# Attention over eight images: on ACT, the high half of a raw softmax tile moves behind the next exponential

### Which function is being tuned?

```python
def layer0(x):                       # 8 heads, ch = 64
    qkv = einsum('oc,bct->bot', qkv_w, group_norm(x)) + qkv_b
    q, k, v = split(qkv.reshape(B * 8, 3 * 64, T), 3, axis=1)
    w = softmax(einsum('bct,bcs->bts', q * scale, k * scale), axis=-1)
    a = einsum('bts,bcs->bct', w, v)
    return x + einsum('oc,bct->bot', proj_w, a.reshape(B, C, T)) + proj_b

def layer1(x):                       # one head of 512 channels
    hn = group_norm(x); q, k, v = conv1x1(hn, ...)
    attn = softmax(einsum('bci,bcj->bij', q, k) * 512 ** -0.5, axis=-1)
    return x + conv1x1(einsum('bcj,bij->bci', v, attn), proj_w, proj_b)
```

### What was edited?

On ACT the high half of the unit one slot back is issued behind this slot's exponential for every unit. VectorE, GpSimd, the DMA queues and TensorE keep their order and their waits.

```diff
                 for b, s in ALL_SLOTS:
                     prepare(b, s)
-                    back = earlier(b, s, 1)
-                    if back in UNIT_NO and not normed(*unit_at(*back)):
-                        split_hi(UNIT_NO[back], *unit_at(*back))
                     if (b, s) in UNIT_NO:
                         exponentials(UNIT_NO[(b, s)], *unit_at(b, s))
-                    if back in UNIT_NO and normed(*unit_at(*back)):
+                    back = earlier(b, s, 1)
+                    if back in UNIT_NO:
                         split_hi(UNIT_NO[back], *unit_at(*back))
```

### Where does the old version spend its time?

One profiled execution on the slowest core, in us unless ns is written; L12 is line 12 of the kernel. 1 busy time (PEld: TensorE's weight loads), 2 busy tenths in 40 slices (PEclk: granted clock), 3 DMA queues, 4 the chain that ended last, 5 costly groups with the idle time before them and its releaser, 6 DMA issues.

```text
span 2798.4 us, 60084 instructions
## 1 busy us (share of the span) xinstructions
PE 2588.9 (93%) x24704; PEld 1592.1 (57%) x24704; DVE 1850.2 (66%) x3455; ACT 1836.6 (66%) x2585; POOL 1238.0 (44%) x893
## 2 busy tenths in 40 slices
PE   7689699999999999999999999999999999999798
PEld 5355354566546665565645665466655666467446
DVE  4478568675777757676677767676676766776424
ACT  2567578666775768656785668766686667766341
POOL 2412665245631656236651556316552366414330
PEclk9879799999999999999999999999999999999899
DMA  8888697788867897788876988778977899678603
GB/s 192 115 170 174 128 207 147 133 175 169 167 140 158 158 191 143 146 162 172 179 148 132 175 176 158 139 155 172 180 150 136 162 178 177 133 128 152 163 16 76
DMA packets 1329505, 429.05 MB, mean 153 GB/s; under 512 B 1254352, under 2 KB 1302608, under 8 KB 1325776
## 3 DMA queue, kind: packets, MB, share of 16 engines
q1 hardware_dynamic: 1326592, 419.97, 77.4%
q10 hardware_dynamic: 2640, 5.24, 0.5%
HBM read 99.28 MB, written 23.07 MB: 44 GB/s over the span
## 4 chain that ended last, share of the span: by engine, by line
PE 70%; DVE 13%; DMA 5%; ACT 4%; issue 4%; POOL 3%; SPq 1%; ACTq 0%; POOLq 0%; DVEq 0%
PE work L642 40%; PE work L725 10%; PE scores L677 9%; PE scores L642 8%; DVE small L1005 5%; DMA probs_t<-probs_hl 4%; DVE probs_hl L1027 3%; ACT probs L872 1%; DVE work L1066 1%; POOL probs_hl L1312 1%; ACT probs_hl L886 1%; PE work L699 1%; DVE small L1010 1%; PE work L831 1%; ACT z_staging L933 1%
## 5 line engine op out<-in xcount | busy, mean ns | idle before, releaser
L872 ACT ACTIVATE probs<-scores,small 128x1024 f32<-128x1024 f32 x576 | 689.2, 1196 | 563.5 <-DVE small L1010 557.0
L1005 DVE TENSOR_REDUCE small<-scores 128x1 f32<-128x1024 f32 x576 | 700.6, 1216 | 491.9 <-PE scores L677 293.8
L1312 POOL TENSOR_TENSOR probs_hl<-probs,probs_hl 128x1024 f16<-128x1024 f32 x256 | 545.3, 2137 | 75.5 <-ACT probs_hl L886 67.9
L1317 POOL TENSOR_TENSOR nat<-staging,nat 128x512 f16<-128x512 f32 x192 | 273.1, 1423 | 681.0 <-ACT nat L908 680.9
L1027 DVE SCALAR_TENSOR_TENSOR probs_hl<-probs,small,probs_hl 128x1024 f16<-128x1024 f32 x320 | 448.6, 1402 | 16.1 <-ACT probs_hl L886 16.1
L642 PE MATMUL work<-z,wqkv_pair 128*128 128x512 f16 x1536 | 371.1, 396 | 78.3 <-POOL z L1348 35.5
L677 PE MATMUL scores<-nat 64*128 64x512 f16 x3072 | 386.7, 386 | 37.7 <-ACT probs L872 32.8
L725 PE MATMUL work<-probs_t,nat 128*64 128x256 f16 x6144 | 370.8, 279 | 32.1 <-DMA probs_t<-probs_hl 31.8
L725 PEld LDWEIGHTS work<-probs_t,nat 128*64 128x64 f16 x6144 | 340.1, 112 | 61.7 <-issue 37.5
L886 ACT ACTIVATE probs_hl<-probs,small 128x1024 f16<-128x1024 f32 x320 | 363.6, 1137 | 11.9 <-DVE small L1023 11.9
L642 PE MATMUL work<-probs_t,att_u 128*128 128x128 f16 x6144 | 354.0, 219 | 13.0 <-ACT staging L905 7.4
(11 more groups left out here) (112 smaller groups left out, 2547.7 us busy)
## 6 DMA issues: line engine op xcount, KB each, us to landing
wide<-w_wide SPq DMA_DIRECT2D x23, 1024.0 KB, 6.0
wide<-x SPq DMA_DIRECT2D x21, 1024.0 KB, 6.1
y<-x_z SPq DMA_DIRECT2D x32, 512.0 KB, 4.4
wqkv_pair<-w_pairs SPq DMA_DIRECT2D x31, 512.0 KB, 4.7
probs_t<-probs_hl SPq DMA_TRANSPOSE x576, 4.5
z_staging<-x SPq DMA_DIRECT2D x32, 256.0 KB, 3.6
att_u<-x SPq DMA_DIRECT2D x16, 512.0 KB, 4.7
wqkv_pair<-w_pairs SPq DMA_DIRECT2D x31, 256.0 KB, 3.9
```

The lines of the kernel that those rows point to most:

```text
L872: nc.scalar.activation(probs32[k % P32_SLOTS], scores[:, k % BANKS0, :, :].rearrange("p a t -> p (a t)"), ACT.Exp, bias=exp_bias[:, k % BA ...
L1005: v.tensor_reduce(neg_max[:, k % BANKS0:k % BANKS0 + 1], scores[:, k % BANKS0, :, :], AX.XY, ALU.max, negate=True).then_inc(neg_max_done, 1)
L1312: g.tensor_tensor(probs_lo[k % BOTH_SLOTS], probs32[k % P32_SLOTS], probs_hi[k % BOTH_SLOTS], ALU.subtract).then_inc(lo_by_gpsimd, 1)
L1317: g.tensor_tensor(split_home(piece, 1), stg[:, STAGE_NO[piece] % 2, :], split_home(piece, 0), ALU.subtract).then_inc(split_done, 1)
```

### What were the times without the change?

| | before |
|---|---|
| time, median of 3 | 2803.67 us |
| the profiled execution | 2800.17 us, span 2798.4 us |
| TensorE busy | 2588.9 us, 93% |
| VectorE busy | 1850.2 us, 66% |
| ACT busy | 1836.6 us, 66% |
| GpSimd busy | 1238.0 us, 44% |
| mean granted TensorE clock | 0.971 of full speed |
| transpositions of probabilities | 576, 4.5 us each from issue to landing (median) |

### Faster or slower?

The kernel now needs 1.7% more time.

The changed kernel takes 2852.64 us (median of four runs, 2849.64 to 2858.93) against 2803.12 us for the kernel before beside it. The ratio is 1.017, 95% interval 1.0139 to 1.0201: slower by 1.7%, 49.5 us. The profiled execution has a span of 2851.1 us against 2798.4 us.

The account below looks back on a forecast made before the run. TensorE was taken to bound the kernel, busy for 93% of the span. From 2803.7 us, -5 us for score-bank waits and +4 us for later transpositions gave about 2803 us; the prediction was 2802 us, range 2788 to 2820.

Parts of the forecast that it names:

- What bounds the kernel: TensorE, busy for 93% of the span, was taken as the bound; ACT's order matters only where TensorE waits for ACT.
- The gain: TensorE's score-bank waits in raw stretches, 8 x 1.3 = 10 us; earlier exponentials end perhaps half, so -5 us.
- Most of the delay is slack: The second product comes five slots after the copy, some 21 us at 4.3 us a slot, absorbing most of the delay.
- The size of the cost: TensorE's later transpositions in raw stretches: 2 x 1.2 x 4 = 10 us at the most, more likely +4 us.
- the two waits of a raw stretch: TensorE's 2 waits for a transposition in a raw stretch of 155 us, 1.7 us in all.
- The slower side: Slack already used up: late copies hold back GpSimd, transpositions and two second products per image; 24 us, about 2828 us; chance 0.20.

### Why was the prediction wrong?

The prediction was 2802 us with a range of 2788 to 2820 us, 66% for no change; the kernel took 2852.64 us, 1.7% longer.

**Main cause.** On ACT the fp16 copy of a raw unit (a softmax tile that isn't scaled) used to run while the next exponential waited for its bias from VectorE. The change puts it behind that wait. TensorE makes the second product of four units at once, and where the copy completes a group of four units, GpSimd's low half, the transposition and TensorE's second product can come late with it. With only the copies that complete a four, 8 of an image's 32, moved behind, the kernel took 2835.84 us (1.0127 times the kernel before) of the full change's 2852.64 us (1.017); with only them put back it took 2816.88 us (1.0056). With one of the 32 put back, the one that completes the first raw group at an image's end, it took 2838.0 us. The other 24 copies make the smaller part (1.0056 with them alone behind), and which waits that part is made of stays open; so does the 5.0 us by which the changed kernel's trace already lags at 100 us.

- **What bounds the kernel: right.** TensorE is busy for 91% of the span; the time went into 37.9 us more of its idle time and 14.8 us more of its matmul time.
- **The gain: wrong.** Earlier exponentials were to end half of the waits for a score bank, -5 us. These waits went from 32.8 to 34.9 us. The exponentials were held by the bias, not by the copy: their wait for it grew from 557.0 to 633.7 us, as the copy no longer fills it. The prediction had said that ACT mostly has nothing to win there, and that some copies would be several us late; it still put 5 us down as a gain, and for the delay it trusted in slack.
- **"Most of the delay is slack": the step that failed.** Slack was taken as an average of five slots, 21 us. It belongs to one chain: copy, low half, transposition, second product, and the copy that completes a group has far less of it. In one steady image, the product of the first raw group already waited 1.37 us for its transposition before the change. There the copy came 8.3 us later; 7.0 us of it vanished on GpSimd, whose order has group-norm instructions for the next image ahead of that low half, and 1.3 us reached TensorE. In the last image, with no next image's group norm there, the copy came 8.6 us later, and the product waited 4.11 us where it had not waited.
- **The size of the cost: wrong.** At most 10 us, likely 4 us, came from letting the two waits of a raw stretch grow by 1.2 us in half of the images. The wait at the first raw group of an image's end grew by 1.3 us or more in every image from the second on, not in half of them; the last image alone lost 14.2 us, with waits of 4.11, 3.56 and 2.51 us that had not been there; and some of the products behind such waits ran in part at half clock, 4.26 us instead of 2.81 us. The total for transpositions rose from 31.8 to 50.3 us.
- **What was not in the sum.** Two more waits follow from the late copy. VectorE's cast of z is held until GpSimd's low half ends, and TensorE's wait for z rose from 12.4 to 17.3 us over six images. And ACT's staging comes one copy later where the copy had filled idle time: TensorE waits about 1 us for it ahead of the row-sum products in each of seven images, 6.9 us that are new, while its waits for staging ahead of other matmuls fell from 20.5 to 16.2 us, so 2.6 us are left as cost.
- **The slower side** was named with its mechanism, late copies that hold back two second products in each image, but at 2828 us and with a chance of 0.20. The mechanism held, for one product in each steady image and three in the last; the price was too low.

### What carries over to other kernels?

Where an in-order engine waits, the instruction ahead of the wait is free and the one behind it pays for all of the wait. Before swapping two, look at what ended the idle time ahead of the second, and follow the first to the consumer that needs the last of its group; an average slack over slots doesn't hold for that one. Here a single copy in 32 made a fifth to three tenths of the loss, and the last image, which is the only one without a next image's work beside it, lost three times as much as a steady one (14.2 and 4.7 us).

### What did the runs show of the hardware?

A wait of TensorE can cost more than its own length: behind waits of 2.72 and 4.11 us the next product took 4.26 and 4.48 us instead of 2.81 and 2.79 us, at a granted clock of 0.64 and 0.61 instead of 1.00. It need not: behind waits of 2.69 and 3.56 us in the same trace the clock was 1.00 and the product took 2.81 us. A short VectorE cast beside a GpSimd subtraction of two SBUF inputs doesn't just slow down: 0.42 us became 1.75 and 1.87 us, and in both cases it ended 0.28 us after the subtraction. So here the start of a GpSimd instruction sets the end of a VectorE one that shares no data with it.
